# Message rounds with interleaved edge products and halved steps in a language-model tower on one Trainium2 core

## Chip, cores and metric

The kernel runs on one NeuronCore of a Trainium2 chip (trn2). The metric is the device time of one execution in microseconds (us).

## The reference

Input x holds 2048 token ids below 64. The computation has three parts, each with an output of shape (1, 2048, 64) that feeds the next: a token tower, windowed attention, and a slice mixer. The change touches the token tower and the first step of attention.

```python
V, C, D, N_ROUNDS, WIN = 64, 8, 128, 3, 4
h = emb[chunks] + pos                                  # 256 chunks of 8 tokens
local = h + mlp2(ln(h), lw1, lb1, lw2, lb2)            # mlp2: gelu(x @ w1 + b1) @ w2 + b2
hmsg = local.mean(axis=2) @ pool_w + pool_b            # one row for each chunk
for _ in range(N_ROUNDS):
    nbr = hmsg[:, idx]                                 # the chunk and its 4 predecessors
    msgs = mlp2(concat([self_e, nbr]), msg_w1, msg_b1, msg_w2, msg_b2)
    agg = (msgs * valid).sum(axis=2) / count
    upd = mlp2(concat([hmsg, agg]), upd_w1, upd_b1, upd_w2, upd_b2)
    hmsg = ln(hmsg + upd)
combined = local + hmsg @ bc_w + bc_b
logits = ln(combined) @ head_w                         # input of the attention
```

Attention projects q, k and v for 8 heads of 8 values, adds a relative bias, takes the softmax over all 2048 positions, and projects. The mixer that follows takes a softmax over 64 slices for each head, sums the rows by slice, attends between the slices, and spreads the result back.

## The kernel before

All work is in one function, tower, with one program for each engine and named semaphores between them; the order on each engine is written out by hand. SyncE (SP) starts the transfers, GpSimd (POOL) prepares folded weights, masks and constants. There are eight PSUM banks of 512 f32 columns.

*First chain* (TensorE L454 to 486, VectorE L1039 to 1074, ScalarE L1540 to 1544). Since a token has only 64 values and 8 places, the first MLP is computed on a table of 4 times 128 rows. VectorE adds position and embedding (L1041), normalises (L1046); TensorE meanwhile multiplies the identity with itself 14 times (keep_clock, L455, filler work), transposes the table (L458), and multiplies it with lw1 (L463) and, behind ScalarE's two gelus, with lw2 (L468). Then come four small folds of weights (L472 to 477), the mean by a one-hot product (L483), and the pool product (L486). An f32 product is executed as two passes, a transpose as one. VectorE prepares the folds' inputs at L1059 to 1062, reads the folds at L1067 to 1070.

*Message rounds* (TensorE L501 to 577, VectorE L1104 to 1147, ScalarE L1545 to 1579), three times, on 256 chunks. hm is multiplied with the neighbour half (bank 1) and the self half (bank 0) of msg_w1, with the first half of upd_w1 (bank 2) and with the identity (bank 3). VectorE copies the neighbour product to nbr (L1107), ScalarE the self product with its bias to selfm (L1549). VectorE forms five shifted sums (L1112), ScalarE takes a gelu of each (L1554), VectorE corrects the first four columns of each (the edge product, L1116), and TensorE accumulates five products in bank 2 (L537, one fold of msg_w2 and upd_w1). One gelu of 256 columns (L1557) and two products of 128 (L543) give the residual in bank 3. VectorE takes its moments (L1134), a reciprocal square root by a polynomial (rsqrt, L1007), and normalises (L1137); TensorE transposes (L575), VectorE scales (L1142). Side work stands in each round: picks of the table rows (L552), a fold for the heads (L523), the bound of the softmax shift (L529, L1076 to 1101), the q, k, v weights (L513), the slice weights (L558), the first heads (L570), copies of the shift by ScalarE (queries_set, L1534), and more keep_clock fillers (L540, L572, L577). In the last round VectorE writes hm_wide for 512 tokens at once (L1145).

*Start of attention.* Heads and normalisation give 512 rows (block 0) and then the next 512 (block 1). Queries and keys of block 0 are split into three bf16 parts (bf16_parts, L1182: first part, rest, cast of the rest, difference) and spread by products with a 0/1 matrix (lifted, L629) into banks 0 to 7; VectorE (L1212, L1215) and ScalarE (L1614) copy them to Ks and Qs with their constants. An attention step n (L960) issues two pairs of scores (L695), the values of step n - 2 (L713, PV_BANK 6), and side work by tokens(n) and under(n) through bank 7. ROWS_AT, QK_AT, VALS_AT, KEYS_AT and HEADS_AT say at which step a block is turned, projected and spread; up to step EARLY tokens(n) comes before the values. The values of step 0 wait for both query copies (q_ok 2), and the scores whose buffer is banks 4 and 5 for the first time (s == 8, step 4) wait for four key tiles (L691). ScalarE takes one exponential of 1024 columns for each pair (L1636). There are 128 steps, then a tail for the last block.

## Time and profile before

| | us |
|---|---|
| median of 3 runs (lowest, highest) | 376.1 (375.29, 376.4) |
| the profiled execution, its own time | 375.95 |
| its span in the trace | 374.1 |
| TensorE busy | 343.1 (92%) |
| ScalarE busy | 286.3 (77%) |
| VectorE busy | 158.3 (42%) |
| GpSimd busy | 26.6 (7%) |

The execution's own time has 1.85 us around the span of its instructions. PE is TensorE's matmuls, PEld its weight loads, ACT is ScalarE, DVE is VectorE, POOL is GpSimd, SP is SyncE. Times in the rows are us from the span's start, a mean or a minimum of one instruction is in ns. Names are those of the SBUF regions: prob holds pre, gel, selfm and upd_g before attention, wT holds h0, hid, zt, local, hm, hm_wide and zn, and pack_early holds a table and the identity.

### The profile page before, as it was taken

To read this page: it belongs to the slowest core of one execution; us is meant where nothing else is said; L and a number is where in the kernel's file an instruction comes from. 1 tells how busy PE (TensorE), PEld (TensorE's weight loads), DVE (VectorE), ACT (ScalarE), POOL (GpSimd) and SP (SyncE) were. 2 spreads that over 40 slices of the span, in tenths; PEclk is the share of its full clock that TensorE was granted. 3 is DMA by queue.
4 is the path that set the end of the run, shared out by engine and by line. 5 is a ranking of instruction groups with operands and counts; after the bars stand their busy time and mean duration, and the time that the engine had idled before them with its cause. 6 is when DMAs were issued, how large, how long until landed. Compare 5 with 4: busy or idle time off the path is not lost.

```text
span 374.1 us, 6253 instructions
## 1 busy us (share of the span) xinstructions
PE 343.1 (92%) x2374; PEld 138.8 (37%) x2374; DVE 158.3 (42%) x539; ACT 286.3 (77%) x354; POOL 26.6 (7%) x35
## 2 busy tenths in 40 slices
PE   5878888799999999999998999999999999978994
PEld 5657777433332221212222213223222223136861
DVE  4646658963456430002445302445214254047541
ACT  1124566787789999999999899999899999924221
POOL 2630000000000000000012100022000031000200
PEclk9999999999999999999999999999999999999898
DMA  8900000011001121000000000000000000000002
GB/s 229 225 3 0 0 2 2 0 44 42 2 2 53 69 60 68 7 2 0 2 3 0 2 0 2 0 2 1 3 0 2 0 2 0 3 1 2 0 2 61
DMA packets 5355, 8.36 MB, mean 22 GB/s; under 512 B 2506, under 2 KB 3786, under 8 KB 5290
## 3 DMA queue, kind: packets, MB, share of 16 engines
q1 hardware_dynamic: 5322, 7.92, 7.7%
q8 instruction: 21, 0.34, 0.4%
q14 instruction: 12, 0.10, 0.1%
HBM read 6.21 MB, written 1.70 MB: 21 GB/s over the span
## 4 chain that ended last, share of the span: by engine, by line
PE 66%; DVE 13%; ACT 10%; issue 8%; DMA 1%; POOL 0%; ACTq 0%; DVEq 0%
PE ps L713 24%; PE ps L695 15%; ACT prob L1636 9%; PE ps L451 3%; PE ps L751 2%; PE ps L762 2%; PE ps L537 2%; PE ps L949 2%; PE ps L771 2%; DVE prob L1112 1%; PE ps L615 1%; PE ps L738 1%; PE ps L498 1%; DMA pack_early<-in_early 1%; PE ps L493 1%
## 5 line engine op out<-in xcount | busy, mean ns | idle before, releaser
L1636 ACT ACTIVATE prob<-ps 128x1024 f32<-128x1024 f32 x256 | 240.1, 1100 | 13.5 <-PE ps L695 13.2
L713 PE MATMUL ps<-prob,vals 128*25 128x512 f32 x1024 | 135.4, 601 | 1.2 <-ACT prob L1636 0.5
L695 PE MATMUL ps<-Qs,Ks 64*128 64x512 bf16 x512 | 93.1, 383 | 4.4 <-ACT Qs L1614 0.8
L695 PEld LDWEIGHTS ps<-Qs,Ks 64*128 64x128 bf16 x512 | 23.1, 93 | 93.8 <-issue 44.7
L435 POOL TENSOR_TENSOR wn<-wn,s 128x512 f32<-128x512 f32 x15 | 15.6, 1043 | 312.0 <-DVE s L1321 312.0
L713 PEld LDWEIGHTS ps<-prob,vals 128*25 128x25 f32 x1024 | 18.8, 102 | 45.4 <-issue 35.0
L451 PE MATMUL ps<-pack_early 128*128 128x128 f32 x144 | 23.6, 310 | 4.6 <-DMA pack_early<-in_early 4.4
L451 PEld LDWEIGHTS ps<-pack_early 128*128 128x128 f32 x144 | 21.2, 219 | 6.4 <-DMA pack_early<-in_early 4.4
L1261 DVE COPY osb<-ps 128x512 f32<-128x512 f32 x3 | 2.1, 692 | 43.3 <-PE ps L713 43.3
L1320 DVE TENSOR_REDUCE s<-wn 128x8 f32<-128x512 f32 x16 | 10.8, 678 | 19.0 <-ACT wn L1625 18.9
L751 PE MATMUL ps<-wc,turned 64*128 64x512 f32 x32 | 15.3, 630 | 0.1
L1308 DVE TENSOR_REDUCE m<-ps 128x8 f32<-128x512 f32 x16 | 10.5, 659 | 8.0 <-PE ps L751 8.0
L1330 DVE COPY wT<-ps 128x512 f32<-128x512 f32 x12 | 8.3, 691 | 11.7 <-PE ps L762 11.6
L762 PE MATMUL ps<-pack_early,wn 128*128 128x128 f32 x64 | 10.7, 291 | 1.2 <-DVE wn L1313 1.1
L762 PEld LDWEIGHTS ps<-pack_early,wn 128*128 128x128 f32 x64 | 7.3, 148 | 11.5 <-POOL wn L435 6.4
L1625 ACT ACTIVATE wn<-wn 128x512 f32<-128x512 f32 x14 | 9.7, 692 | 0.3 <-DVE wn L1313 0.3
L1313 DVE TENSOR_TENSOR wn<-ps,m 128x512 f32<-128x512 f32 x14 | 9.7, 691 | 0.5
L1549 ACT ACTIVATE prob<-ps,pack_early 128x256 f32<-128x256 f32 x3 | 1.4, 475 | 10.9 <-PE ps L504 10.9
L1212 DVE TENSOR_SCALAR Ks<-ps,pack_early 128x512 bf16<-128x512 f32 x8 | 5.8, 747 | 7.5 <-PE ps L648 7.4
L537 PE MATMUL ps<-prob,msg_upd 128*128 128x252 f32 (+4 forms) x30 | 7.2, 388 | 1.8 <-DVE prob L1116 1.8
L751 PEld LDWEIGHTS ps<-wc,turned 64*128 64x128 f32 x32 | 4.2, 185 | 10.9 <-issue 10.8
L1266 DVE RECIPROCAL rec<-ps 128x32 f32<-128x32 f32 x4 | 1.4, 357 | 15.3 <-PE ps L726 15.3
(242 smaller groups left out, 337.3 us busy)
## 6 DMA issues: line engine op xcount, KB each, us to landing
parts_dram<-parts SPq DMA_DIRECT2D x9, 128.0 KB
pack_msg<-in_msg SPq DMA_DIRECT2D x1, 682.0 KB, 6.9
pack_ffn<-in_ffn SPq DMA_DIRECT2D x1, 644.0 KB, 8.6
Qs<-parts_dram SPq DMA_DIRECT2D x6, 96.0 KB
pack_corner<-in_corner SPq DMA_DIRECT2D x1, 516.0 KB, 11.3
turned<-in_ids SPq DMA_DIRECT2D x2, 256.0 KB, 4.9
out<-prob SPq DMA_DIRECT2D x2, 256.0 KB, 3.5
pack_early<-in_early SPq DMA_DIRECT2D x1, 393.5 KB, 3.6
```

Source lines behind the costliest of these rows:

```text
L435: nc.gpsimd.tensor_tensor(wk, wk, s8[:, k % 4, :].unsqueeze(2).to_broadcast([P, H, G]), ALU.mult).then_inc(S["w_ok"], 1)
L451: mm(bank(b)[:, 0:P], ident, ident, start=True, stop=True)
L537: t = mm(bank(2)[:, lo:N], msg_upd[:, :], gel[:, j, lo:N], start=False, stop=(j == DIST - 1), skip_group_check=True)
L695: t = mm(bank(2 * score_buf(s) + i), Ks[rows, J // 4, pair, J % 4 * P:(J % 4 + 1) * P], Qs[rows, c, pair, :], start=True, stop=True)
L713: t = mm(ps[32 * j:32 * j + VM, PV_BANK, :], vals[:, J, j, VW * g:VW * g + VM], prob[:, s, j % 2, :], start=(n in seg_starts), stop=(n + 1 ...
L751: mm(bank(b), xT[rows, 2 * ENDED[k // 4] + k % 4 // 2, :], wc[rows, :], start=True, stop=True).then_inc(S["slog_mm"], 1)
L762: t = tr(bank(b)[:, a * P:(a + 1) * P], wn[:, k % 4, a * P:(a + 1) * P], ident)
L1308: link(v.tensor_reduce(m8[:, s, 0:H], lg, AX.X, ALU.max, negate=True))
L1313: v.tensor_tensor(wk, lg, m8[:, s, 0:H].unsqueeze(2).to_broadcast([P, H, G]), ALU.add).then_inc(S["slog_read"], 1)
L1320: link(v.tensor_reduce(s8[:, s, :], wk, AX.X, ALU.add))
L1625: a(wn[:, k % 4, :], wn[:, k % 4, :], ACT.Exp).then_inc(S["sexp"], 1)
L1636: a(prob[:, s % PROBS, :, :], ps[:, b:b + 2, :], ACT.Exp).then_inc(S["exp_done"], 1)
```

## The change

- First chain: ten fillers instead of fourteen; transposes, scale, hidden products, gelus, second layer and local sum each in two halves of two table tiles; the folds come behind the mean, the two for the heads behind the pool product.
- Rounds: ScalarE copies the neighbour product to nbr, and selfm is gone: VectorE's sum reads the self product in bank 0 and adds the bias itself. The edge product of message j stands between the sums j + 1 and j + 2, the last two behind all sums. The gelu of the update, the residual's products (in two banks), their moments and the transposes go by halves. The fillers inside the rounds go, except two behind each transpose.
- Side work: the shift's bound is read in round one (index 0), taken in the second, split in the third; the head fold moves to the second round, the q, k, v weights behind the residual of the third; the slice weights and ScalarE's eight scalings of them go behind the heads.
- hm_wide's first 512 tokens in two halves.
- Start of attention: for block 0 the middle part isn't cast but read as the upper 16 bits of the f32 rest, and the difference follows at once; the heads' rows of block 1 come behind the first keys and queries; block 1's turn, projection, values and keys each come one step later, as do the first two of the four head products, and EARLY is 7.

The diff, cut to its core:

```diff
+        middle = wn[:, 2, :].bitcast(BF16)[:, 1:2 * H * G:2]
...
         Y_BANKS = ((5, 7), (6, 1))
-        HEAD_BANKS = (0, 1, 2, 5, 3, 3, 6, 6)
-        HEADS_AT = (7, 9, 12, 13)
-        ROWS_AT, QK_AT, VALS_AT = [None, 2, 16, 27], [None, 3, 18, 28], [None, 4, 20, 30]
-        EARLY = 4
-        KEYS_AT = {(1, 0, 0): 5, (1, 0, 1): 6, (1, 1, 0): 8, (1, 1, 1): 10}
+        HEAD_BANKS = (0, 2, 5, 6, 3, 3, 4, 4)
+        HID_BANKS, LOCAL_BANKS, T_BANKS = ((1, 2), (5, 6)), (3, 7), (0, 4)
+        HEADS_AT = (8, 10, 12, 13)
+        ROWS_AT, QK_AT, VALS_AT = [None, 3, 16, 27], [None, 4, 18, 28], [None, 5, 20, 30]
+        EARLY = 7
+        KEYS_AT = {(1, 0, 0): 6, (1, 0, 1): 7, (1, 1, 0): 9, (1, 1, 1): 11}
...
-            keep_clock(7, 14)
...
+            keep_clock(7, 10)
+            for half in range(2):
+                pe.wait_ge(S["z_ok"], half + 1)
+                for e in range(2):
+                    t = tr(bank(T_BANKS[half])[:, e * P:(e + 1) * P], h0[:, 2 * half + e, :], ident)
+                t.then_inc(S["h_T"], 1)
...
+            for half in range(2):
+                pe.wait_ge(S["zT_in"], half + 1)
...
+                    mm(bank(HID_BANKS[half][k])[:, 0:2 * P], W["lw1"][:, k * D:(k + 1) * D],
+                       zt[:, 2 * half * P:2 * (half + 1) * P], start=True, stop=True).then_inc(S["hid_mm"], 1)
+            for half in range(2):
+                pe.wait_ge(S["hid_ok"], 2 * half + 2)
...
+                    a = 2 * half + e
+                    for k in range(2):
+                        t = mm(bank(LOCAL_BANKS[half])[:, e * D:(e + 1) * D], hid[:, k, a * P:(a + 1) * P],
+                               W["lw2"][:, k * D:(k + 1) * D], start=(e == 0 and k == 0), stop=(e == 1 and k == 1),
+                               skip_group_check=True)
+                t.then_inc(S["local_mm"], 1)
+
             pe.wait_ge(S["token_ok"], 1)
             for a in range(PAIRS):
+                if a % 2 == 0:
+                    pe.wait_ge(S["local_ok"], a // 2 + 1)
                 t = mm(bank(4)[:, 0:N], local[:, a, :], is_token[:, a, :], start=(a == 0), stop=(a == PAIRS - 1))
             t.then_inc(S["mean_mm"], 1)
...
             pe.wait_ge(S["mean_ok"], 1)
             mm(bank(5)[:, 0:N], W["pool_w"], mean_c[:, :], start=True, stop=True).then_inc(S["pool_mm"], 1)
+            pe.wait_ge(S["fold_in"], 1)
+            mm(bank(7)[:, 256:256 + V], W["center"], gained_head[:, :], start=True, stop=False,
+               skip_group_check=True)
+            mm(bank(7)[:, 384:384 + V], fln_b_wide[:, :], W["head_w"], start=False, stop=True,
+               skip_group_check=True).then_inc(S["fold_mm"], 1)
...
                 for b in range(2):
...
+                    mm(residual(b), hm[:, b * P:(b + 1) * P], ident, start=True, stop=False, skip_group_check=True)
+                    mm(residual(b), W["ones"], W["upd_b2row"], start=False, stop=False, skip_group_check=True)
...
-                keep_clock(1, 1)
-                pe.wait_ge(S["upd_ok"], r + 1)
...
+                    pe.wait_ge(S["upd_ok"], 2 * r + b + 1)
+                    mm(residual(b), upd_g[:, b * P:(b + 1) * P], W["upd_w2"], start=False, stop=True,
+                       skip_group_check=True).then_inc(S["res_mm"], 1)
...
+                if r == 0:
+
+                    pe.wait_ge(S["sq_ok"], 1)
+                    pe.wait_ge(S["spread_ok"], 1)
+                    mm(bank(0)[:, 0:P], W["ones"], squares[:, :], start=True, stop=False, skip_group_check=True)
+                    mm(bank(0)[:, P:P + 1], W["ones"][0:H, :], spread[:, 2:3], start=False, stop=True,
+                       skip_group_check=True).then_inc(S["sq_mm"], 1)
+                if r == 1:
+                    pe.wait_ge(S["fold_ok"], 2)
+                    mm(bank(7)[:, 0:P + V], W["bc_wT"], head_rhs[:, :], start=True, stop=True).then_inc(S["heard_mm"], 1)
                 if r == 2:
...
-
+                    pe.wait_ge(S["pick_ok"], 4)
...
                     for k in range(4):
+                        if k == 3:
+                            pe.wait_ge(S["qv_ok"], 1)
                         local_heads(k, HEAD_BANKS[k], 0)
-                else:
-                    keep_clock(1, 3)
-                pe.wait_ge(S["zn_ok"], r + 1)
                 for b in range(2):
-                    t = tr(bank(4)[:, b * P:(b + 1) * P], zn[:, b, :], ident)
+                    pe.wait_ge(S["zn_ok"], 2 * r + b + 1)
+                    t = tr(bank(1)[:, b * P:(b + 1) * P], zn[:, b, :], ident)
                 t.then_inc(S["zn_T"], 1)
-                keep_clock(1 if r < 2 else 3, 2)
...
+                keep_clock(3, 2)
+            pe.wait_ge(S["heard_ok"], 1)
             for k in range(4):
+                pe.wait_ge(S["hm_ok"], ROUNDS + 1 + k // 2)
                 heard_heads(k, HEAD_BANKS[k], 0).then_inc(S["head_mm"], 1)
...
+            pe.wait_ge(S["wx_ok"], 4)
+            for a in range(4):
+                mm(bank(7)[:, a * 2 * G:(a + 1) * 2 * G], wx2[:, a, :, :].rearrange("p e i -> p (e i)"), W["slice2"],
+                   start=(a == 0), stop=False, skip_group_check=True)
+            mm(bank(7), ident, W["b_slice8"], start=False, stop=True, skip_group_check=True
+               ).then_inc(S["slice_mm"], 1)
+            pe.wait_ge(S["nat_ok"], 1)
...
+            def lifted(side, part, g, b, apart):
...
+                    moving = middle[rows, :] if part == 1 else parts[rows, 0, part, :]
+                    t = mm(bank(b + apart * i), lift[rows, g, part, :], moving,
                            start=(part == 0), stop=(part == 2))
...
-            keep_clock(7, 13)
-            rows_turned(0, 7)
+            keep_clock(3, 8)
+            rows_turned(0, 6)
...
-            for part, ready in enumerate((S["p0_ok"], S["mid_ok"], S["parts_ok"])):
+            for part, ready in enumerate((S["p0_ok"], S["qk_ok"], S["parts_ok"])):
                 pe.wait_ge(ready, 1)
...
+                lifted("q", part, 0, 0, 2)
+                t = lifted("k", part, 0, 1, 2)
+                if part == 0:
+                    pe.wait_ge(S["slice_ok"], H)
                     keep_clock(7, 1)
...
-                    pe.wait_ge(S["q_first"], 2)
+                    pe.wait_ge(S["q_first"], pr + 1)
...
+            dve.wait_ge(S["fold_mm"], 2)
+            v.tensor_copy(head_rhs[:, P:P + V], bank(7)[:, 256:256 + V])
+            v.tensor_copy(head_bias[:, :], bank(7)[:, 384:384 + V])
+            v.tensor_copy(head_rhs[:, 0:P], ident).then_inc(S["fold_ok"], 1)
...
+            def bound_read():
 
                 dve.wait_ge(S["sq_mm"], 1)
...
+            def bound_taken():
...
+                link(v.scalar_tensor_tensor(out=shift[:, 6:7], in0=shift[:, 0:1], scalar=-2.0, in1=shift[:, 7:8],
+                                            op0=ALU.mult, op1=ALU.add))
+                v.tensor_scalar(fast[:, :], shift[:, 6:7], FAST_RANGE, None, ALU.is_le).then_inc(S["path_ok"], 1)
+
+            def shift_parts():
+
                 link(v.tensor_copy(shift_b[:, 0:1], shift[:, 0:1]))
...
-                dve.wait_ge(S["nbr_mm"], r + 1)
-                link(v.tensor_copy(nbr[:, DIST - 1:DIST - 1 + N], bank(1)[:, 0:N]))
-                dve.wait_ge(S["self_ok"], r + 1)
-                if r >= 1:
-                    dve.wait_ge(S["gel_raw"], DIST * r)
-                for j in range(DIST):
-                    v.tensor_tensor(pre[:, j, :], selfm[:, :], nbr[:, j:j + N], ALU.add).then_inc(S["pre_ok"], 1)
-
-                for j in range(DIST):
+                def neighbour(j):
...
+                    v.scalar_tensor_tensor(out=pre[:, j, :], in0=bank(0)[:, 0:N], scalar=W["msg_b1"],
+                                           in1=nbr[:, j:j + N], op0=ALU.add, op1=ALU.add).then_inc(S["pre_ok"], 1)
...
+                def edge(j):
                     dve.wait_ge(S["gel_raw"], DIST * r + j + 1)
                     v.tensor_tensor(gel[:, j, 0:DIST - 1], gel[:, j, 0:DIST - 1], fix[:, j, :], ALU.mult
                                     ).then_inc(S["gel_ok"], 1)
+
+                dve.wait_ge(S["nbr_ok"], r + 1)
+                dve.wait_ge(S["self_mm"], r + 1)
+                if r >= 1:
+                    dve.wait_ge(S["gel_raw"], DIST * r)
+                neighbour(0)
+                neighbour(1)
+                for j in range(2, DIST):
+                    edge(j - 2)
+                    neighbour(j)
+                edge(DIST - 2)
+                edge(DIST - 1)
...
-                    softmax_shift()
+                    bound_taken()
                 if r == 2:
+                    shift_parts()
                     dve.wait_ge(S["path_ok"], 1)
                     is_fast = dve.value_load(fast[0:1, 0:1], min_val=0, max_val=1)
...
+                for b in range(2):
+                    dve.wait_ge(S["res_mm"], 2 * r + b + 1)
+                    ins = v.bn_stats(st[:, b, :], residual(b))
...
+                    v.tensor_scalar(zn[:, b, :], residual(b), mv[:, b, 0:1], y[:, b:b + 1],
+                                    ALU.subtract, ALU.mult).then_inc(S["zn_ok"], 1)
+                if r == 0:
+                    bound_read()
...
+                if c == 0:
+                    v.tensor_tensor(pt[:, 2, :], r_, middle, ALU.subtract).then_inc(S["parts_ok"], 1)
+                    return
                 v.tensor_copy(pt[:, 1, :], r_).then_inc(S["mid_ok"], 1)
-                dve.wait_ge(S["mid_ok"], c + 1)
+                dve.wait_ge(S["mid_ok"], c)
...
-            head_rows(rows_of[1])
             dve.wait_ge(S["lift_mm"], 1)
             for pr in range(2):
...
+                keys(0, 0, pr, 1 + 2 * pr)
             dve.wait_ge(S["lift_mm"], 2)
             queries(1, 7)
+            head_rows(rows_of[1])
...
+            for half in range(2):
+                cols = slice(2 * half * P, 2 * (half + 1) * P)
+                for k in range(2):
+                    act.wait_ge(S["hid_mm"], 2 * half + k + 1)
+                    a(hid[:, k, cols], bank(HID_BANKS[half][k])[:, 0:2 * P], ACT.Gelu, bias=W["lb1"][:, k:k + 1]
+                      ).then_inc(S["hid_ok"], 1)
...
-                a(selfm[:, :], bank(0)[:, 0:N], ACT.Identity, bias=W["msg_b1"]).then_inc(S["self_ok"], 1)
+                cp(nbr[:, DIST - 1:DIST - 1 + N], bank(1)[:, 0:N]).then_inc(S["nbr_ok"], 1)
...
-                a(upd_g[:, :], bank(2)[:, 0:N], ACT.Gelu, bias=upd_bias[:, 0:1]).then_inc(S["upd_ok"], 1)
+                for b in range(2):
+                    a(upd_g[:, b * P:(b + 1) * P], bank(2)[:, b * P:(b + 1) * P], ACT.Gelu, bias=upd_bias[:, 0:1]
+                      ).then_inc(S["upd_ok"], 1)
...
-                if r == 0:
+                if r == 1:
                     act.wait_ge(S["heard_mm"], 1)
                     cp(heard_rhs[:, :], bank(7)[:, 0:P + V]).then_inc(S["heard_ok"], 1)
...
+                if r == 2:
                     queries_set(1)
-                if r == 2:
                     act.wait_ge(S["qv_mm"], 1)
                     cp(qv[:, :], bank(6)[:, 0:3 * P]).then_inc(S["qv_ok"], 1)
                     queries_set(2)
...
-            act.wait_ge(S["hm_ok"], ROUNDS + 1)
+            act.wait_ge(S["hm_ok"], ROUNDS + 2)
...
             for c in range(2, SPANS):
                 wide_heard(c)
 
+            act.wait_ge(S["slice_mm"], 1)
+            act.wait_ge(S["temp_ok"], 1)
+            for h in range(H):
+                a(wc[:, h * G:(h + 1) * G], bank(7)[:, h * G:(h + 1) * G], ACT.Copy,
+                  scale=inv_temp[:, h:h + 1]).then_inc(S["slice_ok"], 1)
```

## Rows read from the trace of the kernel before

**Rows 1.** Windows: length; busy (count) PE, PEld, DVE, ACT, POOL; PEclk; DMA share, GB/s.
```profile
21.18:32.77 11.59, 9.40 (x53) 7.93 (x53) 6.80 (x31) 5.00 (x10) 0.52 (x1) 1.00 0.01 2
...
64.34:76.12 11.78, 9.17 (x63) 4.97 (x63) 10.67 (x45) 9.06 (x13) 0.00 (x0) 1.00 0.00 0
76.12:350.00 273.88, 264.52 (x1875) 78.43 (x1875) 101.05 (x300) 247.11 (x288) 15.60 (x15) 1.00 0.04 13
```

**Rows 2.** The chain that ended last, first chain: start, length, engine and line.
```profile
4.39 5.92 PE ps L451 x28
...
14.48 2.05 PE ps L468 x16
...
17.39 2.01 PE ps L483 x8
```

**Rows 3.** The chain that ended last, second message round (starts at 32.77).
```profile
32.77 0.70 PE ps L503 x2
33.47 0.45 PE ps L504 x2
...
34.50 1.76 DVE prob L1112 x5
...
36.39 2.42 PE ps L537 x10
38.84 0.48 ACT prob L1557
...
39.37 0.73 PE ps L543 x4
40.12 0.51 DVE st L1032 x2
...
42.48 0.74 DVE wT L1137 x2
```

**Rows 4.** Timeline, third round and start of attention: start, length, instruction [idle before <-releaser].
```profile
51.69 0.50 DVE L1032 BATCH_NORM_STATS2 st<-ps 128x6 f32<-128x128 f32 x2 [3.21 <-PE ps L543]
...
55.32 0.81 DVE L1145 TENSOR_SCALAR wT<-ps,pack_early 128x512 f32<-128x512 f32 x1 [0.54 <-PE ps L575]
...
64.82 0.37 ACT L1603 COPY turned<-ps 128x256 f32<-128x256 f32 x1 [2.59 <-PE ps L598]
...
67.99 0.43 DVE L1189 CAST parts<-wn 128x512 bf16<-128x512 f32 x1
...
75.25 0.75 DVE L1215 TENSOR_SCALAR Qs<-ps,shift 128x512 bf16<-128x512 f32 x1
...
76.12 1.06 PE L713 MATMUL ps<-prob,vals 128*25 128x512 f32 x8
76.22 0.42 DVE L1195 COPY turned<-ps 128x256 f32<-128x256 f32 x1 [0.23 <-PE ps L598]
76.56 1.40 DVE L1212 TENSOR_SCALAR Ks<-ps,pack_early 128x512 bf16<-128x512 f32 x2
...
77.64 1.13 PE L615 MATMUL ps<-turned,qv 128*128 128x256 f32 x4
...
80.40 0.71 PE L623 MATMUL ps<-qv,turned 128*128 128x128 f32 x4
```

**Rows 5.** Timeline, first chain, VectorE.
```profile
8.09 1.11 DVE L1046 TENSOR_SCALAR wT<-pack_early,mv,rs 128x128 f32<-128x128 f32 x4
...
12.98 1.06 DVE L1059 TENSOR_SCALAR fln_b_wide<-pack_msg,pack_early 128x128 f32<-128x128 f32 x1
```

**Rows 6.** TensorE's fillers until 12 us: count, min/median/max ns.
```profile
L451 PE MATMUL ps<-pack_early x28: 273/421/583, 4.4 to 10.0; 128*128 128x128 f32 x28
```

**Rows 7.** Groups of instructions by line and shape, VectorE: busy us, mean ns.
```profile
L1112 DVE TENSOR_TENSOR prob<-prob,nbr 128x256 f32<-128x256 f32 x15 | 5.3, 419 | 1.7 <-ACT prob L1549 1.7
...
L1107 DVE COPY nbr<-ps 128x256 f32<-128x256 f32 x3 | 1.3, 424 | 2.4 <-PE ps L503 2.4
...
L1142 DVE TENSOR_SCALAR wT<-ps,pack_early 128x256 f32<-128x256 f32 x2 | 1.1, 544 | 1.1 <-PE ps L575 1.1
```

More of the change, by code:

```diff
@@ L266, in bank, with residual @@
             return ps[:, b, :]
+        def residual(b):
+            return bank(3)[:, 0:D] if b == 0 else bank(4)[:, N:N + D]
         steps, seg_starts = step_order()
@@ L364, in _ @@
                 parts_out(c, 0)
-                sp.wait_ge(S["mid_ok"], c + 1)
+                sp.wait_ge(S["mid_ok"], c)
                 parts_out(c, 1)
@@ L1055, in _ @@
             for a in range(PAIRS):
-                v.tensor_tensor(pos2[:, a, :], pos2[:, a, :], W["lb2b"], ALU.add)
+                ins = v.tensor_tensor(pos2[:, a, :], pos2[:, a, :], W["lb2b"], ALU.add)
+            link(ins)
+            for half in range(2):
+                dve.wait_ge(S["local_mm"], half + 1)
+                two = slice(2 * half, 2 * half + 2)
+                v.tensor_tensor(local[:, two, :], bank(LOCAL_BANKS[half])[:, 0:2 * D].rearrange("p (a d) -> p a d", a=2),
+                                pos2[:, two, :], ALU.add).then_inc(S["local_ok"], 1)
             dve.wait_ge(S["msg_in"], 16)
```

155 lines of the change are left out of this document (44 added, 111 removed).

## Prediction

> **What bounds the kernel now.** I read the windows by stage first. From 76.12 to 350 us TensorE is busy for 264.5 of 273.9 us, with ScalarE close behind at 247.1; nothing of that stage's steady part is changed, so whatever moves its start moves the end by as much. Before it neither is full: TensorE works 9.4 of the 11.6 us of a message round, at a granted clock of 1.00, and in the start of attention VectorE has 10.7 of 11.8 us [rows 1]. So what is in front of 76 us is one chain of dependent steps, and the chain of waits gives its links: the fillers, embedding and pooling from 4.39 us until the first round starts at 21.18 [rows 1, 2], then three rounds of 11.6 us with the same links [rows 3], then the start of attention [rows 4]. The end, from 350 us on, only changes place.
>
> **First chain in two parts.** The fourteen fillers are 28 passes, 5.92 us, until 10.3 [rows 2], while VectorE's normalised rows start at 8.09, 0.26 apart and 0.34 long, and are all there at 9.20 [rows 5]: TensorE is late by its own fillers. The passes stand 0.21 apart, 421 ns long in the median, the shortest 273 [rows 6]: half rate (1.2 GHz) first, full rate (2.4 GHz) by the end of the fillers. Twenty passes end at 8.62, and the first two rows are there at 8.69. Two transposes at half rate (0.42 long, 0.21 apart) are ready at 9.36, the other two at 9.87; the scale and shift of 256 columns takes 0.54 [rows 7], so the halves are ready at 9.94 and 10.45. Their weights landed before (the chain never waits for them). Four products of 256 columns: 0.70 for the first, 0.44 more for each [rows 3], from 9.98: 10.7, 11.1, 11.6, 12.0; gelus of 0.48 behind each [rows 3], the last at 12.5. The second layer is 16 passes, 2.05 us [rows 2]; TensorE is free for it at 11.85, so it ends at 13.9, and the first half is added on VectorE meanwhile. Pooling, 2.01 us [rows 2], follows at 13.8 without a gap and ends at 15.8. Mean (0.42), pool product (0.70) and bias (0.48) give 17.5. The fold products (about 0.5) lie beside the mean copy. Round one starts at 17.55, not 21.18: **3.6 us**. VectorE's fold preparation now stands between local and mean: with the 1.06 us that its first instruction took beside a GpSimd copy [rows 5] it needs 1.4 and just fits between 14.4 and 15.8; the ident copy behind the last hm could cost up to 0.25 on the same ground. I take 0.
>
> **Rounds.** Before, from a round's start: neighbour product 0.70, self product to 1.15, ScalarE's self copy 0.48, five sums from 1.73, and only behind all five the edge products, so that TensorE starts its five products at 3.62 and ends at 6.04; gelu 0.48, residual 0.73, statistics from 7.35 [rows 3]. After: ScalarE's neighbour copy, 0.37 as its like at 64.82 [rows 4], is ready at 1.15 together with the self product, so the sums begin at 1.19, not 1.73. A sum now reads PSUM and takes a bias. Nothing in the trace has just that form; its bounds are 0.42 (the sum from SBUF, and the plain PSUM copy) and 0.54 (PSUM with two per-partition scalars) [rows 7]. I take 0.48, 0.40 apart, between the two since it has one such scalar. With an edge product (0.08 more for VectorE) behind each gelu of 0.42, edge 0 is done at 2.3, the others about 0.5 apart, and edge 4, which waits for the fifth gelu, at 4.42. TensorE keeps up (0.43 a product), and its last one, alone, takes 0.70: 5.16 where it was 6.04, so 0.88 gained. Bounds: 0.2 worse with 0.54, 0.2 better with 0.42.
> VectorE: DVE Perf Modes (the Trainium skill), in the section on the TRN2 errata, gives a PSUM source 62 cycles more than an SBUF one, 0.065 us. By it the sums on the path would take 0.2 us a round more, 0.6 us in all, and the time would be 370.0. The trace doesn't agree: 424 ns from PSUM beside 419 ns from SBUF, both 256 columns [rows 7].
> The gelu in two parts of 0.37, the second 0.25 behind, and two passes of 0.49 behind it: 0.07 gained. Statistics of the first half now lie under the second product: of 0.51 only 0.28 is left on the path, 0.21 gained. The two normalised halves, 0.33 apart in the 0.74 [rows 3], release their transposes one by one: 0.11. Together **1.27 a round, 3.8 us in three**. Each round's side work stands in a gap: on VectorE 1.3 us at most (bound, or the shift's parts) in the 1.7 us between the last edge and the first residual; bound_read (0.45) in round one, behind the normalised rows, beside transposes of 0.77; on ScalarE the picks end 1.6 us before the next neighbour copy. The register read in round three has no price in the trace: it lies inside a gap of 3.21 us on VectorE, and ScalarE's inside one of 2.59 [rows 4], of which the eight scalings moved there (0.2 each) now fill 1.75. Bounds 0 and 1 us; I take 0, as some 0.5 us of gap stays on each engine.
>
> **Heads.** hm_wide in halves of 0.54 [rows 7] instead of one of 0.81 [rows 4] lets the first heads start 0.27 earlier, and TensorE then has work until the second half is there: **0.3 us**. Block 0 and its normalisation are as before, so the rows of block 0 stand 7.7 us earlier.
>
> **Start of attention.** The cast of 0.44 goes from the parts chain [rows 4], and the rows of block 1 no longer stand before the keys, so the first scores come forward, and the first six exponentials with them. But attention's products wait for the last query copy, at 75.25 to 76.00 [rows 4], on bank 6. VectorE has the same work up to there, without the cast but with a wait of 0.5 for the lifted keys that the rows used to fill: 76.08 in the old times, nothing gained. Then it gets worse. Block 1's turn moves from step 2 to 3, behind the first values and one pair of scores (76.12 to 77.64 before [rows 4], so 76.16 to 77.70 now), and ends at 78.1; VectorE's copy and the two keys of banks 4 and 5 need 1.74 (76.22 to 77.96 before [rows 4]) and are done at 79.86. Step 4's scores wait for these keys, since they are the first in those banks; TensorE, after the next values, is there at 79.1. That stall of 0.8 is new, the turn (0.37) now lies in the full stretch, and a wait of 0.2 before the value rows [rows 4] goes: about **1.1 us lost**. No DMA is moved past another; SP sends block 1's parts about a microsecond later within the loop, for use at step 16.
>
> **Sum.** 3.6 + 3.8 + 0.3 - 1.1 = 6.6. The profiled execution took 375.95 us (span 374.1), the median of three is 376.1: 369.4.
>
> **Rivals.**
> 1. The clock comes up late in the first chain. Eight passes of fillers are gone, and TensorE pauses from 8.6 on. At half rate the four hidden products end at 13.4, not 12.0, for a loss of 1.3 us: 370.7; with more of the chain at half rate 372. For it: the full rate came only after some 5 us of unbroken passes [rows 2, 6]. Against: transposes fill most of the gap. 0.13.
> 2. Slower: the rounds run at half rate. The single fillers behind the message products and the three behind the picks go, and those filled its pauses. If the clock falls to 1.2 GHz, ten message passes of 0.427 take 4.3 us and end at 6.9 instead of 5.2, the first two products add 0.85, residual and transposes 0.6: 3.3 us a round, 9.9 in three, with 379 at the end even without the heads. It decides from two rounds on (6.6 us is the whole gain). Against: the round's gaps without fillers are 0.7 us at most by my times, and the granted clock stood at 1.00 in rounds in which TensorE was busy for 9.4 of 11.6 us [rows 1]. 0.04. TensorE: Matmul & The Clock Gate (the Trainium skill), Part 1, says that the throttled state is the default and activity releases it; by that rule fillers removed could make this case, and in the rounds the trace neither shows it nor excludes it.
> 3. The stall in step 4 doesn't come, or ScalarE's backlog hides it: 368.3. For it: the exponentials that step 4 needs are as early as before. 0.11.
> 4. Sums of 0.54 and a register read that shows, on VectorE in round three or on ScalarE before block 0's copy: 0.7 and up to 1: 370.1 to 371.1. 0.12.
> 5. My sum, 368.4 to 370.8 with the bounds of its terms: 0.60.
>
> **Numbers.** 369.4; the range 367.7 to 372.1 leaves out the half-rate rounds and the tails. Under 0.3% (1.1 us) a measurement of this kernel can't tell a change. Faster 0.95, same 0.01, slower 0.04.
>
> **What would show it.** First neighbour product at 17.5; rounds of 10.3 us; first message product 2.4 us into a round and edge products between sums; statistics of the first half under the residual's second product; scores at step 4 waiting for VectorE's keys for some 0.8 us; values of step 0 6 to 8 us earlier than 76.12. Wrong if passes of 421 ns appear after 10 us, if VectorE idles in round three between the shift and the statistics with the residual ready, or if the saturated stretch starts less than 5 us earlier.

## The result and the profile after

The median is 372.99 us (369.65 to 374.15, nine executions), beside 375.95 of the kernel before on the same chip: a ratio of 0.9909 [0.9883, 0.9935]. The forecast was 369.4 in 367.7 to 372.1. The sign was right; of 6.6 us, 3.0 came. The profiled execution took 373.59 us (span 371.8).

Windows of the kernel after, cut at its own round starts and at the first values; columns as in [rows 1]. The last line is the tail, from the last values to the end. Below it stands the tail of the kernel before.

```profile
17.14:28.37 11.23, 9.24 (x47) 6.94 (x47) 9.17 (x35) 5.18 (x10) 3.13 (x5) 1.00 0.01 2
28.37:38.73 10.36, 9.09 (x44) 6.61 (x44) 6.82 (x30) 5.33 (x11) 0.00 (x0) 1.00 0.00 0
38.73:49.19 10.46, 9.31 (x50) 6.97 (x51) 7.16 (x33) 7.02 (x11) 0.00 (x0) 1.00 0.00 0
57.33:69.22 11.89, 8.42 (x58) 4.46 (x59) 10.33 (x44) 10.12 (x13) 0.00 (x0) 0.99 0.00 0
69.22:72.60 3.38, 3.38 (x14) 0.60 (x14) 0.00 (x0) 0.87 (x1) 0.00 (x0) 0.52 0.00 0
69.22:350.00 280.78, 270.74 (x1886) 82.32 (x1887) 101.13 (x300) 246.21 (x286) 15.59 (x15) 0.98 0.04 12
325.41:371.80 46.39, 38.15 (x286) 26.33 (x286) 21.89 (x62) 11.23 (x31) 3.08 (x3) 0.90 0.06 13
```

```profile
328.73:374.10 45.37, 36.63 (x286) 25.05 (x286) 21.95 (x62) 11.25 (x31) 3.08 (x3) 0.93 0.06 13
```

Read against [rows 1]: round one starts 4.04 us earlier. Rounds two and three take 10.36 and 10.46 us where 11.6 stood, but round one still takes 11.23, with GpSimd at work in 3.13 of them. The first values come at 69.22, 6.90 us before the old 76.12. But TensorE then runs 3.4 us at half its clock (0.52), and in the tail the mean is 0.90 (0.93 in the kernel before). The last values stand at 325.41, in the kernel before at 328.73: 3.3 of the 6.9 us are left.

The chain that ended last, kernel after, first chain (answers to [rows 2]) and second round (to [rows 3]).

```profile
8.01 1.12 DVE wT L1049 x4
9.15 0.56 DVE wT L1054
...
9.84 1.97 PE ps L470 x8
11.81 1.78 PE ps L477 x16
13.59 1.77 PE ps L486 x8
15.39 0.44 DVE prob L1074
...
15.87 0.71 PE ps L493 x2
16.61 0.48 DVE wT L1079
```

```profile
28.37 0.70 PE ps L515 x2
...
30.82 2.76 PE ps L526 x10
...
33.60 0.38 ACT prob L1593
...
34.02 0.50 PE ps L531 x2
...
34.55 0.57 DVE st L1155 x2
```

The fillers are no longer on the chain; VectorE's table rows start it now, and TensorE goes from hidden products (L470) to second layer (L477) to pooling (L486) without a gap. The last message product ends 5.21 us into the round.

VectorE in round one and two, timeline, and GpSimd in round one.

```profile
17.27 1.31 DVE L1083 COPY head_rhs<-pack_early 128x128 f32<-128x128 f32 x1
18.40 0.88 DVE L1118 SCALAR_TENSOR_TENSOR prob<-ps,pack_early,nbr 128x256 f32<-128x256 f32 x2
19.36 0.93 DVE L1123 TENSOR_TENSOR prob<-prob,pack_msg 128x4 f32<-128x4 f32 x1
20.21 0.47 DVE L1118 SCALAR_TENSOR_TENSOR prob<-ps,pack_early,nbr 128x256 f32<-128x256 f32 x1
...
29.60 0.88 DVE L1118 SCALAR_TENSOR_TENSOR prob<-ps,pack_early,nbr 128x256 f32<-128x256 f32 x2 [1.29 <-PE ps L516]
30.57 0.16 DVE L1123 TENSOR_TENSOR prob<-prob,pack_msg 128x4 f32<-128x4 f32 x1
...
32.65 0.16 DVE L1123 TENSOR_TENSOR prob<-prob,pack_msg 128x4 f32<-128x4 f32 x1 [0.41 <-ACT prob L1589]
```

```profile
17.24 1.01 POOL L431 MEMSET vals<- 128x1024 f32 x1
18.18 0.32 POOL L432 MEMSET vals<- 128x128 f32 x1
18.37 1.90 POOL L434 TENSOR_TENSOR pack_corner<-pack_corner 128x1024 f32<-128x1024 f32 x1
```

The first edge product took 0.93 us for four columns where the next round's takes 0.16, and it ends with GpSimd's product over pack_corner (the corner product below), at 20.27 (18.37 + 1.90). In the kernel before, that product lay at 19.81 to 21.71, ahead of the sums; the earlier chain moved the round onto it.

TensorE at the start of attention, kernel after.

```profile
69.22 1.92 PE L715 MATMUL ps<-prob,vals 128*25 128x512 f32 x8 [1.37 <-ACT prob L1672]
71.08 1.04 PE L697 MATMUL ps<-Qs,Ks 64*128 64x512 bf16 x4
...
72.60 1.06 PE L715 MATMUL ps<-prob,vals 128*25 128x512 f32 x8
74.60 0.61 PE L697 MATMUL ps<-Qs,Ks 64*128 64x512 bf16 x4 [0.94 <-DVE Ks L1244]
```

Values take 1.06 us at full rate and took 1.92 here, behind a pause of 1.37. Then step 4's scores wait 0.94 for VectorE's keys.

The spans of the nine executions are 367.8 to 372.3, and they follow their mean clocks: 367.8 at 1.00, 371.8 at .983. (The mean leaves out the start: in the kernel before, PEclk reads 1.00 from 4.4 to 8.1 us while the fillers' passes take 421 ns, the time of half rate.) I call 2 x (1 - clock) x span an execution's half-rate time, 12.6 us for the profiled one. A line through the nine gives 367.9 at full clock and 0.34 us for each of those. For the kernel before, lines through the three sets of executions below give 372.3 to 372.8, with 0.17 to 0.24 us for each us of half-rate time. At full clock, then, the change is worth an estimated 4.4 to 4.9 us, not 3.0.

### The profile page after: what moved, and what is told of

It reads as the page before. It is cut to its first block, busy times and chain, and to the rows that moved or that the text cites. A ratio compares the mean times of both kernels' runs of the same rounds, so it can differ in the third digit from the quotient of the medians.

```text
span 371.8 us, 6188 instructions
## 1 busy us (share of the span) xinstructions
PE 342.6 (92%) x2340; PEld 134.8 (36%) x2340; DVE 159.6 (43%) x538; ACT 287.9 (77%) x359; POOL 26.3 (7%) x35
## 4 chain that ended last, share of the span: by engine, by line
PE 65%; DVE 12%; ACT 12%; issue 9%; DMA 1%; POOL 0%; DVEq 0%; ACTq 0%
PE ps L715 24%; PE ps L697 15%; ACT prob L1672 10%; PE ps L753 2%; PE ps L764 2%; PE ps L951 2%; PE ps L773 2%; PE ps L526 1%; PE ps L615 1%; PE ps L740 1%; PE ps L510 1%; PE ps L456 1%; DMA pack_early<-in_early 1%; PE ps L505 1%; DVE m L1340 1%
## 5 line engine op out<-in xcount | busy, mean ns | idle before, releaser
L456 PE MATMUL ps<-pack_early 128*128 128x128 f32 x106 | 17.8, 315 | 4.5 <-DMA pack_early<-in_early 4.3
L456 PEld LDWEIGHTS ps<-pack_early 128*128 128x128 f32 x106 | 15.8, 225 | 6.3 <-DMA pack_early<-in_early 4.3
L1362 DVE COPY wT<-ps 128x512 f32<-128x512 f32 x12 | 8.3, 692 | 11.7 <-PE ps L764 11.6
L764 PE MATMUL ps<-pack_early,wn 128*128 128x128 f32 x64 | 10.3, 282 | 1.2 <-DVE wn L1345 1.1
L1589 ACT ACTIVATE prob<-prob 128x256 f32<-128x256 f32 x15 | 6.2, 416 | 4.0 <-DVE prob L1118 3.9
L526 PE MATMUL ps<-prob,msg_upd 128*128 128x252 f32 (+4 forms) x30 | 8.3, 414 | 0.8 <-DVE prob L1123 0.8
```

Source lines behind the costliest of these rows:

```text
L456: mm(bank(b)[:, 0:P], ident, ident, start=True, stop=True)
L526: t = mm(bank(2)[:, lo:N], msg_upd[:, :], gel[:, j, lo:N], start=False, stop=(j == DIST - 1), skip_group_check=True)
L764: t = tr(bank(b)[:, a * P:(a + 1) * P], wn[:, k % 4, a * P:(a + 1) * P], ident)
```

## The experiments

They ran in three sets on three chips: the first four, the next four, and the last four, each beside the kernel before (medians 375.48, 375.53 and 375.55; its mean clock .992 in the median each time). Each has four to twelve executions, so medians less than a us apart say little by themselves.

**Fillers ahead of the first values.** Five more behind step 2's scores.

```diff
+                        if n == 2:
+                            keep_clock(UNDER, 5)
```

> The changed kernel with five more identity products on TensorE at step 2 of attention, behind the scores, where it idles from 67.9 to 69.2 us. Theory A (the pause lets the clock fall): no stretch at 1.2 GHz around the first values; they take 1.0 us instead of 1.86, the second values follow 1.9 us behind the first instead of 3.4, and slow values of the time (372 to 374) become rarer: median 371.5 (370 to 372.5). Theory B (the clock falls by chance or for what came before): first values again at half rate, distribution and median unchanged at 373.0. Theory C: the fillers delay the first values themselves by up to 1 us: 374.

Measured 371.91 (370.44 to 373.89), ratio 0.992 [0.9893, 0.9947], clocks .983 to .997. In its profile the first values take 1.06 us; but so they do in a later profile of the kernel after without these fillers, so one profile settles nothing. The median is as theory A has it; alone it is inconclusive.

**The old steps for the side work.**

```diff
-        HEADS_AT = (8, 10, 12, 13)
-        ROWS_AT, QK_AT, VALS_AT = [None, 3, 16, 27], [None, 4, 18, 28], [None, 5, 20, 30]
-        EARLY = 7
-        KEYS_AT = {(1, 0, 0): 6, (1, 0, 1): 7, (1, 1, 0): 9, (1, 1, 1): 11}
+        HEADS_AT = (7, 9, 12, 13)
+        ROWS_AT, QK_AT, VALS_AT = [None, 2, 16, 27], [None, 3, 18, 28], [None, 4, 20, 30]
+        EARLY = 4
+        KEYS_AT = {(1, 0, 0): 5, (1, 0, 1): 6, (1, 1, 0): 8, (1, 1, 1): 10}
```

> The changed kernel with the old step numbers of block 1's turn, projection, values, keys and heads and EARLY = 4; all else of the change stays. Theory A (the new step numbers cost 1.1 us at step 4 and 0.65 at step 12, as keys come behind a turn that stands behind the first values): step 4's scores don't wait, step 12's neither, and the stretch from the first values to the scores of step 14 is 1.5 to 1.9 us shorter than in the changed kernel at equal clock; median 371.2. Since the turn now stands in the pause before the first values, the clock may stay up too: then 370. Rival: the stalls were hidden by ScalarE's six-deep backlog, no gain: 373.0. Second rival: the old numbers stall at step 4's value rows: within 0.3 us of the changed kernel.

Measured 369.36 (368.28 to 371.04), ratio 0.9839 [0.981, 0.9868]. From the first to the last values its profile has 254.27 us, the kernel after 256.19, both with a half-rate stretch at their start. Moving block 1 one step later cost about 1.9 us. The median is lower than forecast (369.36 for 371.2); its clocks were higher than those of the kernel after, .993 in the median.

**GpSimd's corner product behind the second hm.**

```diff
             pool.wait_ge(S["corner_in"], 16)
+            pool.wait_ge(S["hm_ok"], 2)
```

> The changed kernel with GpSimd's subtraction of 1024 columns (1.90 us, beside the first edge products of round one) held back until hm of round two is there. Theory A (VectorE's instruction with two SBUF inputs waits for the end of GpSimd's instruction): the first edge product of round one takes 0.16 us, not 0.93, round one lasts 10.4 us instead of 11.2, all later stages stand 0.8 us earlier; median 372.2 with the same scatter. Rival: the edge product waits for the gelu or for TensorE: round one stays at 11.2, 373.0.

Measured 371.64 (371.28 to 373.31), ratio 0.9914 [0.9881, 0.9947]. Its windows of rounds one and two:

```profile
17.27:27.72 10.45, 9.24 (x46) 6.92 (x46) 8.40 (x35) 5.18 (x10) 1.26 (x4) 1.00 0.01 2
27.72:38.09 10.37, 9.10 (x44) 6.62 (x44) 6.83 (x30) 5.34 (x11) 1.90 (x1) 1.00 0.00 0
```

Round one fell from 11.23 to 10.45, and the product's 1.90 us in round two cost nothing there: it begins with the round and is over before the first edge product. The rival falls. The median lies 3.8 us below that of the kernel before beside it, where the kernel after had 3.0; that is four executions, at clocks of .983 to .989.

How much the product costs depends on where it falls. Seven profiles, the first of the kernel after among them, have round one and its GpSimd work unchanged, and there the round takes 11.05 to 11.68 us. In the profile of the next experiment the product came later, at 20.29, and held the fourth edge product until its end:

```profile
20.71 1.49 DVE L1125 TENSOR_TENSOR prob<-prob,pack_msg 128x4 f32<-128x4 f32 x1
```

```profile
20.29 1.90 POOL L434 TENSOR_TENSOR pack_corner<-pack_corner 128x1024 f32<-128x1024 f32 x1
```

**The late key tile a step earlier.**

```diff
-        HEADS_AT = (8, 10, 12, 13)
+        HEADS_AT = (8, 11, 12, 13)
...
-        KEYS_AT = {(1, 0, 0): 6, (1, 0, 1): 7, (1, 1, 0): 9, (1, 1, 1): 11}
+        KEYS_AT = {(1, 0, 0): 6, (1, 0, 1): 7, (1, 1, 0): 9, (1, 1, 1): 10}
...
```

The waits of the side work that guard the shared bank are changed to fit.

> The changed kernel with the last key tile of block 1 spread at step 10 instead of 11, and the second head product at step 11 instead of 10. Theory A (the second scores of step 12 wait for VectorE's copy of that key tile): the wait of 0.65 us at step 12 goes and the scores of step 14 stand 0.65 us nearer to the scores of step 4; median 372.4. Rival: ScalarE's exponentials, not the key, set that step: the distance from step 4 to step 14 is unchanged, 373.0.

Measured 373.3 (371.15 to 374.31), ratio 0.9931 [0.9903, 0.996]. First to last values: 253.98 us, 0.7 less than the 254.69 of the kernel after at full rate (below): theory A for the step. But the tail of its profile took 48.3 us (46.39 in that of the kernel after), and the clocks of the six were .982 to .993, so the median shows none of it.

**Fillers in the tail's pauses.** Four ahead of the last turn, three ahead of the last projection.

```diff
+                keep_clock(0, 4)
                 turn(SPANS - 1)
...
                 att_turned(c, 2)
+                keep_clock(0, 3)
                 projection(c, 3)
```

> The kernel after, with seven fillers of zeros in the pauses of the tail: four before the last span's turn and three between the last turn and the last projection. Theory A (what is missing of the gain is the clock: TensorE runs at 1.2 GHz for some 8 to 13 us of an execution, much of it in the tail, and that begins behind a pause of TensorE): the half-rate stretch of the tail goes from most executions, the mean granted clocks go from .983 to 1.0 up to .993 to 1.0, the median goes from 373.0 down to 370.0 to 371.5. Theory B (the pauses of the tail don't set it off): clocks spread as before, median 372.5 to 373.5, the fillers cost nothing to 0.3 us.

Measured 371.49 (369.78 to 375.22, twelve executions), ratio 0.9906 [0.9877, 0.9936], clocks .982 to 1.00, median .9915. The kernel after had a median clock of .986 in twelve on another chip. It leans to theory A and doesn't show it: three executions were still at .982 to .983, and the kernel without these fillers has executions at .998 to 1.00 too.

**The four edits together.**

The diffs of the fillers, the old steps, the corner product and the tail, as above.

> The kernel after with all four edits together: fillers at the start of attention, the old steps for the side work, GpSimd's corner product behind the neighbour copy, and the seven fillers of the tail. If the causes add: 1.6 us for the steps and up to 0.9 for GpSimd's corner at full clock, so that an execution at a clock of 1.0 takes 366.5 to 367.3 us, and the median 367 to 368.5. If the late key and the corner are the same slack counted twice: 368.5 to 370.

(GpSimd's product waits for the second hm here too, as in the corner experiment.) Measured 368.08 (367.21 to 370.26), ratio 0.9818 [0.9786, 0.985], clocks .987 to 1.00. At full clock the line through its six spans gives 365.4 us, 2.5 less than the kernel after: steps (1.9 to 2.1) and corner product (0.8) add, within 0.4. The fillers' part is in the experiment without them, below.

**The five sums first, then the five edge products.**

```diff
-                neighbour(0)
-                neighbour(1)
-                for j in range(2, DIST):
-                    edge(j - 2)
-                    neighbour(j)
-                edge(DIST - 2)
-                edge(DIST - 1)
+                for j in range(DIST):
+                    neighbour(j)
+                for j in range(DIST):
+                    edge(j)
```

> The kernel after with the five sums of a round ahead of its five edge products, in place of one behind each. Theory: the last sum is what the last head waits for, and each product between the sums puts it off by 0.16 us at most, while the edge products behind all sums are then not what the path waits for before GpSimd's part; by the chain of before a round that ends its products after the sums is longer: rounds two and three go from 10.36 and 10.46 to 10.9 to 11.1 us, round one, where GpSimd's corner product is over by then, from 11.23 to 10.9 to 11.1; the median 373.5 to 374.5. Rival (the order is worth nothing, the gain per round is the neighbour copy by ScalarE and the gelu in two parts): rounds of 10.3 to 10.5, round one 10.4 to 10.6, median 372 to 373.

Measured 374.9 (371.73 to 379.25), ratio 0.9983 [0.9956, 1.0009]. Round two has 10.98 us where the kernel after has 10.36, round one 11.14. The order is worth 0.6 of the 1.2 us a round; the rival falls. The median is 0.4 above the forecast. (The reasoning in that text is turned about in one place: it is TensorE that idles until the first edge product.) Its clocks were low too, .973 to .998.

**Only the first chain, on the kernel before.** The edit is the first chain's part of the change, of which this is the start:

```diff
-            keep_clock(7, 14)
-            pe.wait_ge(S["z_ok"], 1)
+            keep_clock(7, 10)
+            for half in range(2):
+                pe.wait_ge(S["z_ok"], half + 1)
...
```

> The kernel before with only the first chain in two parts; rounds, heads and attention stay as before. Theory: the first chain is worth 3.6 to 4.1 us by itself (round one starts at 17.1 to 17.6 in place of 21.18), and attention starts that much earlier with its own waits unchanged: the median 371.5 to 372.5, so that all the rest of the change together (rounds, heads, steps of the side work) brings -0.5 to +1.5 us. Rival (the earlier start is lost again at the keys or at the clock): 373.5 to 375.

Measured 373.86 (372.18 to 377.07), ratio 0.9983 [0.9956, 1.0011]. Round one starts at 17.09, and the first values come at 73.76: of 4.09 us only 2.36 are left. The median is as the rival has it, but neither the keys nor the clock took the 1.7 us. VectorE and GpSimd in its round one:

```profile
18.83 3.46 DVE L1127 TENSOR_TENSOR prob<-prob,nbr 128x256 f32<-128x256 f32 x5 [0.58 <-ACT prob L1567]
```

```profile
19.30 2.05 POOL L430 TENSOR_TENSOR pack_corner<-pack_corner 128x1024 f32<-128x1024 f32 x1
```

Five sums of 0.42 took 3.46 us, not 1.76 [rows 3]: one of them, the third, took 2.12 (from 19.51) beside the corner product (until 21.35), and the round took 13.29. In the kernel after two sums that read PSUM ran in 0.88 us under the same product (18.40, beside 18.37), and only the small edge product was held. So the new form of the sum protects the change.

**The kernel after once more.**

> The kernel after, unchanged, beside the others on this chip. If the clocks of its executions are a property of the kernel: .983 to 1.0 again, the longest and the shortest execution 3.5 to 5 us apart, median 372 to 373.5, an execution at a clock of 1.0 at a span of 367.5 to 368.3. If they are a property of the chip that it ran on: a mean clock of .99 or more and a median of 370 to 371.

Measured 373.48 (370.42 to 374.32, twelve executions), ratio 0.9935 [0.9914, 0.9957], clocks .982 to .998: 2.1 us less than the kernel before beside it, not 3.0. The clocks go with the kernel, not with the chip: beside it the kernel before ran 29 executions at a median of .992. In its profile the first transfer landed 0.6 us later (4.14 us long, not 3.53), and round one began at 18.18, 1.04 later. The other 0.4 us is TensorE's rate: all twenty filler passes and the four transposes have a median of 421 ns, the last of them starting at 10.1, where in the first profile of this kernel passes of 273 ns appear before the fillers end at 8.4.

**Old steps and late corner product, no fillers.**

> The kernel after with the old steps and GpSimd's corner product behind the neighbour copy, without any filler more. If the fillers of the combined kernel earned nothing but a steadier clock: the last values at 321.3 to 321.8 (321.52 with the fillers) where no half-rate stretch lies ahead of them, a span of 365.0 to 365.8 at a clock of 1.0, the median 367.5 to 369.5 with clocks of .985 to 1.0. If the fillers at the start of attention are needed: first values of 1.92 us and the last values 1.2 to 1.6 us later.

(GpSimd's product waits for the second hm, as before.) Measured 368.0 (366.53 to 369.34), ratio 0.9809 [0.9773, 0.9846], clocks .987 to .998: as good as with the fillers, which thus earned nothing that shows. The last values come at 320.86, a little before the forecast range. First to last values at full rate, in this kernel, before, and after:

```profile
68.22:320.86 252.64, 246.78 (x1739) 65.49 (x1739) 86.44 (x256) 238.69 (x262) 12.50 (x12) 1.00 0.04 14
```

```profile
76.12:328.73 252.61, 246.76 (x1739) 65.59 (x1738) 86.64 (x256) 239.67 (x264) 12.52 (x12) 1.00 0.04 14
```

```profile
70.06:324.75 254.69, 247.38 (x1740) 65.86 (x1740) 86.66 (x256) 238.79 (x262) 12.52 (x12) 1.00 0.04 14
```

The third is the repeat of the kernel after, whose start was at full rate. With the old steps the stretch is the old one to 0.03 us, only 7.90 us earlier; the change's steps cost it 2.08. TensorE's rows show where: two waits for keys, at step 4 and at step 12.

```profile
73.95 0.61 PE L697 MATMUL ps<-Qs,Ks 64*128 64x512 bf16 x4 [0.94 <-DVE Ks L1244]
...
94.96 0.39 PE L697 MATMUL ps<-Qs,Ks 64*128 64x512 bf16 x2 [0.52 <-DVE Ks L1244]
```

Value by value against the kernel before, each counted from its first values, the kernel after is 1.38 behind once the turn and the first wait are past, and 2.08 from the second wait on; the kernel with the early key tile stays at 1.4.

**One gelu again for the update.**

```diff
-                for b in range(2):
-                    a(upd_g[:, b * P:(b + 1) * P], bank(2)[:, b * P:(b + 1) * P], ACT.Gelu, bias=upd_bias[:, 0:1]
-                      ).then_inc(S["upd_ok"], 1)
+                a(upd_g[:, :], bank(2)[:, 0:N], ACT.Gelu, bias=upd_bias[:, 0:1]).then_inc(S["upd_ok"], 2)
```

> The kernel after with the last gelu of a round in one instruction again, the residual products and the statistics still in halves. The prediction has 0.07 us for the gelu in parts, and 0.21 for statistics under the second product, which stand even with one gelu as long as that product is behind the first (the gelu of 0.48 in place of 0.37 for the first half delays the first, and the second starts 0.12 behind it): rounds two and three go from 10.36 and 10.46 to 10.4 to 10.65 us, attention starts 0.2 to 0.6 us later, median 0.1 to 0.6 us above the kernel after beside it. Rival (the two parts cost as much as they bring): rounds within 0.03 us of those after.

Measured 374.18 (372.13 to 375.3), ratio 0.997 [0.9949, 0.9992]. Round two has 10.49 us, the kernel after 10.36: 0.13 for the two parts, where the prediction had 0.07. The rival falls. Three rounds of it are 0.4 of the 0.7 in the median; its clocks were lower too (median .983 beside .986), and how the rest divides isn't shown.

**No fillers at steps 0 to 2.**

```diff
-                        if n in (1, 2):
-                            keep_clock(UNDER, 1)
...
-                            keep_clock(UNDER, 2)
-                        if n == 1:
-                            keep_clock(UNDER, 1)
+                            pass
```

> The kernel after without the single fillers at steps 0 to 2 of attention. Theory (what starts a half-rate stretch there is a TensorE that pauses ahead of the first values): nearly every execution has it, the stretch before 73 us is as long or longer than after's 3.4 us, mean clocks .980 to .990, an execution at a clock of 1.0 not seen, the median 373.5 to 375. Rival (these fillers are nothing to the clock): clocks as after, median as after beside it or up to 0.4 us less, since four passes are gone.

Measured 374.74 (372.69 to 376.21), ratio 0.9984 [0.9965, 1.0004], ten executions at .973 to .988, median .979. Its windows before and behind the first values:

```profile
62.00:69.96 7.96, 3.73 (x33) 1.10 (x30) 6.97 (x27) 7.79 (x9) 0.00 (x0) 0.89 0.00 0
69.96:74.50 4.54, 4.54 (x22) 0.77 (x22) 1.00 (x3) 1.94 (x2) 0.00 (x0) 0.50 0.00 0
```

TensorE was busy for 3.73 of 7.96 us, fell to 1.2 GHz, and stayed there through 4.5 us of unbroken work; from 75.02 its clock is 1.00 again. Nine of its ten clocks lie below all twelve of the kernel after beside it (.982 to .998), so what starts the stretch here is a TensorE that pauses ahead of the first values. What the fillers are worth is less clear: the median rose by 1.3 us, but here the executions' own times have 2.2 to 2.8 us around their spans, and all other kernels have 1.8 to 1.9. By spans the medians are 372.1 and 371.7, so 0.4 us lies in the kernel's work, and where the other 0.9 comes from is open. TensorE: Matmul & The Clock Gate (the Trainium skill), Part 1, says that activity releases the throttle; this run agrees.

## Why the prediction was right and wrong

The result lies 3.6 us above the forecast. The terms that failed are the rounds (1.1 us too much, 0.8 of it the corner product in round one), the start of attention (1.0 too little, of it 0.7 a key tile that was not followed) and the clock, which had no term (an estimated 1.4 to 1.9); the first chain gave 0.4 more than forecast.

**First chain, 3.6: right, with some luck.** 4.04 in the profile. The halves were ready when they should be, TensorE idled only 0.30 us before the transposes and 0.22 before the hidden products, and it ran at full rate from the transposes on, so rival 1 fell. But full rate came before the fillers ended, where the working has the transposes at half rate. In the repeat they were, and round one began 13.30 us behind the landing of the first transfer, not 12.87 (16.83 in the kernel before): 3.5 us gained, for the 3.6 worked out. The ident copy took 1.31 us beside a GpSimd memset (0.22 without, in the run with the first chain only), but the first sum stands 1.26 us into the round where round two has 1.23: taken 0, and 0 it was.

**Rounds, 3.8: right in two, wrong in the first.** The three rounds gave 2.67 us. Rounds two and three took 10.36 and 10.46 where 10.3 was forecast, at a clock of 1.00 (rival 2 fell). The links came out as worked: edge 0 done at 2.36 (2.3), edge 4 at 4.44 (4.42), the last product at 5.21 (5.16). The sum's 0.48 was the value taken, 478 ns, so rival 4 fell too:

```profile
L1118 DVE SCALAR_TENSOR_TENSOR prob<-ps,pack_early,nbr 128x256 f32<-128x256 f32 x15 | 6.9, 478 | 2.6 <-PE ps L516 2.6
```

The register read in round three showed nowhere. The step that failed is "1.27 a round, 3.8 us in three": round one was taken as like the others, and the corner product, which stood safely ahead of it, was not moved along with the 3.6 us. It cost 0.8 us here (10.45 without it), 0.6 to 1.2 in the other profiles. I had seen GpSimd hold VectorE in [rows 5] and priced it only in the first chain.

SBUF — State Buffer (the Trainium skill), Who interferes with whom, has this rule: a VectorE instruction with two SBUF inputs contends with a GpSimd instruction that reads SBUF; one with a single SBUF input doesn't, unless it runs in a mode that takes both ports, as a copy can. The rows agree with the first two parts, 0.93 us for the edge product beside 0.88 for two sums from PSUM under the same corner product; the ident copy of 1.31 us, with one SBUF input, would be the third part, and no run here shows in which mode it ran.

**Heads, 0.3: 0.2 came.** From the end of round three to the first values the kernel before takes 20.22 us (from 55.90), the kernel after 20.03 (from 49.19). The start of attention was to give nothing there, and the two aren't told apart.

**Start of attention, -1.1: the mechanism right, the size wrong.** The stall at step 4 came, 0.94 for the forecast 0.8 (rival 3 fell), and with the turn inside the full stretch 1.38 were lost by then, not 1.1. The key tile that moved from step 10 to 11 was not followed at all; it was late at step 12, for 0.7. Together 2.08.

**The clock: no term at all.** "Nothing of that stage's steady part is changed" is true of the instructions and not of their rate. The kernel before has a median clock of .992, the kernel after .986 to .987, which is 6.0 and about 10 us of half-rate time by the measure above; at the 0.31 to 0.34 us each that the lines of the kernel after give, the 4 more are 1.2 to 1.4 us. With each kernel's own slope the difference is 1.7 to 2.4. Both are estimates. Rival 2 had the clock in the rounds only, where TensorE has the pauses that I looked at; the rate fell at the start of attention and in the tail instead.

The balance, at full clock: 4.04 in the first chain (forecast 3.6), 2.67 in the rounds (3.8), 0.19 up to the first values (0.3), less 2.08 in the steps (1.1), is 4.8 us where 6.6 was forecast; the lines give 4.4 to 4.9. Measured were 3.0, so 1.4 to 1.9 us went to the clock. Without the corner product the rounds would give 3.5, and the first chain's 0.4 too much covers what they and the heads lack: in the kernel with the product moved the first values came 7.9 us earlier (68.22, with a first transfer that landed 0.3 earlier) where 7.7 was forecast, and that this fits is luck in part. None of the three signs named for a wrong prediction showed in this kernel's first profile (in the repeat one transpose of 421 ns starts at 10.1).

Left open: what sets off the half-rate stretch of the tail. In the profile of the kernel after it begins at about 332 us, a few us behind TensorE's pauses of 0.81 and 0.78 us; but the kernel before and the kernel of old steps and late corner product have both pauses, 0.81 and 0.78, and no such stretch behind them in their profiles (the kernel before has one of 3.4 us at 351). All three kernels with the old steps have better clocks (.993 to .996 in the median); why was not tested.

## What to carry to other kernels

When a stage moves forward, move everything that doesn't move with it onto the same time axis: work of GpSimd that was ahead of a stage can come to lie in it, and a VectorE instruction there that reads both inputs from SBUF, however small (four columns here), waits for its end. Where side work is put a step later in a saturated loop, follow each tile to its first reader; two tiles late by less than a us each, with the turn, cost 2.1 of the 6.9 us gained up to there. And judge an edit of one us at a like clock, by a stretch of the trace between two fixed instructions, for medians move by as much with the clock.

## What was not expected of the hardware

- The same kernel's executions differ by their granted clocks: .982 to 1.00, with spans from 367.8 to 372.5, and small edits go with another distribution (median .979 without the fillers at steps 0 to 2, .983 with the sums first or with one gelu, .993 with old steps and late corner product, .986 in the kernel after).
- A four-column product on VectorE (0.16 us) took 0.75 to 1.49 beside a GpSimd product of 1024 columns, each time until that product's end, and a 128-column copy (0.22) took 1.31 beside a memset.
- The first transfer, the same in all kernels, lands 3.84 to 4.88 us into the span; with the new first chain round one begins 12.87 to 13.30 us behind it.
